# Eight layers on one core: the issue order inside a cross-attention round is rearranged

## The chip, the core and the metric

The kernel runs on one core of one Trainium2 chip. Its engines are TensorE (PE, with PEld for its weight loads), VectorE (DVE), ScalarE (ACT), GpSimd (POOL) and SyncE (SP, which only issues DMAs). They run side by side and meet through semaphores. Each engine takes its own instructions strictly in the order in which the program wrote them, so an instruction that waits holds up everything behind it on that engine. The metric is the device time of the whole program in microseconds (us), lower is better.

## The reference, cut to what matters

The input x is 4 batches of 512 rows of 128 features, the context 4 batches of 77 rows. Eight residual layers follow one another. Three of them are cross attentions with 16 heads, and only these are touched:

```
x = x + L0_xattn(layernorm(x), ctx)   # exp feature maps of queries, keys, values, 16 values per head
x = x + L0_ffn(...)                   # shared and routed experts
x = x + L1_xattn(layernorm(x), ctx)   # softmax(q k / sqrt(8)) v, then Wo
x = x + L1_ffn(...)                   # top-1 routing with a capacity
x = x + L2_xattn(...) ; x = x + L2_ffn(...)
x = x + L3_xattn(layernorm(x), ctx, mask)   # softmax with an extra zero logit, masked keys
x = x + L3_ffn(...)                   # self attention and experts
```

## The kernel before, in words

A unit is one layer of one batch. Units 0 to 3 are the first cross attention (two query blocks of 128 columns each), units 8 to 11 the second and units 20 to 23 the fourth layer's (one query block each, the last with a mask). They are worked through in a pipeline: `run(i)` is round i, and one round holds the queries of unit i + 1, the raw products of unit i, the scores and values of unit i - 1, and the end of unit i - 2.

Each part is a generator that stops after every step. `weave` calls them one step at a time, in the order of a list of numbers between 0 and 1 that stands beside each generator. The number is only a sort key. All five engines call the same `order` with generators of their own and the same lists, so a number moves a step on TensorE and the matching steps on VectorE and ScalarE (and POOL and SP where they have any).

The steps of a round on TensorE, with the names that the text uses, and the PSUM banks in which they write:

- **raw 0 to raw 3** (L581): products of queries and keys, banks 0 to 3, one matmul each per query block. VectorE takes the maximum of all four banks at once (L1624, the *reduce*). Then **mxT** (L604): the maxima are transposed into bank 3, and VectorE copies them (L1637), which the next round's bank 3 waits for.
- **scores 0 to 3** (L630): transposed scores, banks 4 to 7, read by four exponentials on ScalarE (L1286).
- **values 0 to 3** (L617): bank 0, copied out by VectorE (L1666). Values 3 of a unit come in the next round, at the head of its end.
- **finT 0 to 3** (L659): four transposes each, turns in banks 2 and 3, normalised by VectorE (L1687, L1691).
- **finN** (L667): the normalised outputs are transposed back, one group per query block, banks 2 and 3, copied by ScalarE (L1297).
- **outp** (L671 to L677): output projection, bank 2, added into x by VectorE (L1698, the *residual add*).
- **turn** (L571): transposes of the next unit's normalised x, bank 1, copied by ScalarE (L1228). Then **Q** (L579): its query projections, bank 1 and, for two blocks, bank 0, read by ScalarE (L1236, L1238, L1241).

The banks are fixed: a step waits until the engine that read the bank's last content is done with it.

Beside rounds 10 and 11, `route(0)` and `route(1)` are woven in: the routing of the second layer's experts. VectorE takes the layernorm statistics of the finished x (L1525, L1530, L1533), POOL the power (L2216), VectorE normalises (L1538), TensorE transposes the result in bank 1 (L805, called **T**), ScalarE copies it (L1369), TensorE makes the **logits** in bank 1, VectorE picks the expert in a chain of small operations, and TensorE ends with a product over rows (**rank**) in bank 1. Its numbers are n / 20 + 0.4. Steps with numbers above 1 come when everything else of the round has been issued.

The lists before the change, for the steps of TensorE: raw 0.03, 0.25, 0.5, 0.75, mxT 0.95; scores 0.06, 0.31, 0.56, 0.81; values 0 to 2 at 0.38, 0.63, 0.88; the end of the older unit at 0.12 (values 3) and then 0.40, 0.47, 0.54, 0.61 (finT), 0.68 and on (finN, outp), in rounds 10 and 11 at 0.15, 0.20, 0.25, 0.30, 0.35, 0.40; turn 0.62, Q 0.78 and 0.84.

Of the kernel before, what the change touches and what calls it, by code (L numbers as in the profile page):

```python
# [130 lines left out]
def weave(*streams):  # L131


    def time(k):
        s, n = streams[k], at[k]
        if isinstance(s[1], list):
            return s[1][min(n, len(s[1]) - 1)]
        return n / s[1] + (s[2] if len(s) > 2 else 0)

    at, live = [0] * len(streams), set(range(len(streams)))  # L140
    while live:
        k = min(live, key=lambda i: (time(i), i))
        try:
            next(streams[k][0])
            at[k] += 1
        except StopIteration:
            live.remove(k)
# [22 lines left out]
def program(nc, A, out):  # L170
    with ExitStack() as ctx:
# [181 lines left out]
        two = lambda ap: ap.rearrange("p (c n) -> p c n", c=2)  # L353
# [16 lines left out]
        units = [(kind, b) for kind in ("l0x", "l0f", "l1x", "l2x", "l2f", "l3x") for b in range(NB)]  # L370
        att = {"l0x": a0, "l1x": a1, "l3x": a3}
# [139 lines left out]
        def tensor(e, w):  # L511
# [640 lines left out]
            def hook(name, places=()):  # L1152
# [4 lines left out]
                elif name == "experts3":  # L1157
                    banks.only(range(8))

            order(norm, ahead, front, back, tail, prepare, route, capacity, l2_prepare, self_norms, first, second, maxima, third, fourth, tail4,  # L1160
                  route3, place3, experts3, gate, shared, place0, experts0, gather0, hook)


        def scalar(e, w):
# [318 lines left out]
            def experts3():  # L1483
# [15 lines left out]
                def middle(i):  # L1499
# [12 lines left out]
                yield from steps3(up, turn3, middle, lambda i: idle(1))  # L1512

            order(norm, ahead, front, back, tail, prepare, route, capacity, l2_prepare, self_norms, first, second, maxima, third, fourth, tail4,
                  route3, place3, experts3, gate, shared, place0, experts0, gather0, lambda *a: None)


        def vector(e, w):
# [685 lines left out]
            for r in range(4):  # L2204
                m = e.tensor_scalar(SEL[:, r, :], ones[:, :], msk[:, 38 + r:39 + r], None, ALU.mult)
            m.then_inc(*init("sel"))
            order(norm, ahead, front, back, tail, prepare, route, capacity, l2_prepare, self_norms, first, second, maxima, third, fourth, tail4,
                  route3, place3, experts3, gate, shared, place0, experts0, gather0, hook)

# [362 lines left out]
        def order(norm, ahead, front, back, tail, prepare, route, capacity, l2_prepare, self_norms, first, second, maxima, third, fourth, tail4,  # L2572
# [5 lines left out]
            def cross(i):  # L2578
                return 0 <= i < 24 and units[i][0] in att

            def run(i, *more, norm_at=(0.1, 0.3, 0.32, 0.5, 0.55), ahead_at=(0.62, 0.78, 0.84)):


                if i in RING:
                    hook("banks", RING[i])
                first = i in (0, 8, 12, 20)
                streams = []
                if cross(i) and first:
                    streams.append((ahead(i), [0.0, 0.01, 0.02]))
                if i < 24:  # L2590
                    streams.append((front(i), [0.03, 0.25, 0.5, 0.75, 0.95] if cross(i) else FRONT[units[i][0]]))
                if cross(i - 1) and i != 12:
                    streams.append((back(i - 1), [0.06, 0.31, 0.38, 0.56, 0.63, 0.81, 0.88]))
                elif i not in (0, 8, 12):
                    n = BACK[units[i - 1][0]]
                    streams.append((back(i - 1), 2 * n, 0.05) if i == 20 else (back(i - 1), n, 0.2))
                if cross(i - 2) and i not in (12, 13):
                    streams.append((tail(i - 2), [0.12] + [0.15 + 0.05 * n if i >= 10 and i <= 12 else 0.4 + 0.07 * n for n in range(8)]))
                if i < 23 and i != 11:
                    streams.append((norm(i + 1), list(norm_at)))  # L2600
                    if cross(i + 1) and not i + 1 in (8, 20):
                        streams.append((ahead(i + 1), list(ahead_at)))
                weave(*streams, *more)

            weave((prepare(a0), 7), (norm(0), 5))
            for i in range(4):
                run(i)
# [18 lines left out]
            weave(part(23, 36), (gather0(0), [0.2, 0.25, 0.3, 0.35, 0.8]), (prepare(a1), 6),  # L2626
                  (islice(second_rows, 4), [0.45, 0.5, 0.55, 0.9]), (norm(8), [0.81, 0.84, 0.85, 0.97, 0.98]))
            run(8, part(36, 46), (second_rows, [0.28, 0.3]), norm_at=(0.32, 0.37, 0.38, 0.56, 0.6))
            run(9, (gather0(2), [0.01, 0.02, 0.03, 0.04, 0.45]), (gather0(3), [0.06, 0.07, 0.57, 0.58, 0.98]),
                norm_at=(0.5, 0.55, 0.56, 0.75, 0.8), ahead_at=(0.85, 0.93))  # L2630
            hook("l1x0")
            run(10, (route(0), 20, 0.4))
            run(11, (route(1), 20, 0.4))
            weave((back(11), [0.06, 0.31, 0.38, 0.56, 0.63, 0.81, 0.88]), (tail(10), [0.05 * n for n in range(9)]), (route(2), 20, 0.45))
            hook("banks", range(8))
            weave((tail(11), 1))
# [15 lines left out]
            for i in range(19):  # L2652
                b, g = i // 4, i % 4
                streams = []
# [166 lines left out]
```

## Time and profile before

| | |
|---|---|
| median of 3 runs | 1191.08 us (1189.24 to 1193.7) |
| the profiled execution | 1192.22 us, its span 1190.4 us |
| granted TensorE clock, mean | 0.863 |
| PE, DVE, ACT, POOL busy | 79%, 51%, 37%, 19% of the span |

The span is that of the trace, from its first to its last instruction. A row of a timeline begins with its start and its duration in us; a bracket at its end gives the idle time of the engine before it and what ended it. On the time axis of the trace, rounds 1 to 3 begin at about 39, 65 and 96 us, rounds 10 and 11 at 370.5 and 415.8, rounds 22 and 23 at 703.7 and 741.9.

### The profile page before, as it was taken

What the parts mean: (1) busy time and instruction counts of PE and PEld (TensorE: products, weight loads), DVE (VectorE), ACT (ScalarE), POOL (GpSimd) and SP (SyncE); (2) the same over time, 40 slices, a digit from 0 to 9 for tenths busy, and PEclk for the clock granted to TensorE, in tenths of its full rate; (3) what the DMA queues carried; (4) which work ended last, traced back from release to release, by engine and by line L of the source; (5) the groups of instructions that cost most, each with busy time, mean ns of one, the idle gap of its engine ahead of it and who ended that gap; (6) DMA issues with size and microseconds to landing.
All of it is one profiled execution on the core that took longest, in us unless ns stands there. A gap on an engine that the chain in (4) does not pass through costs nothing.

```text
span 1190.4 us, 15395 instructions
## 1 busy us (share of the span) xinstructions
PE 937.2 (79%) x5738; PEld 504.9 (42%) x5738; DVE 609.8 (51%) x1629; ACT 436.5 (37%) x750; POOL 225.6 (19%) x226
## 2 busy tenths in 40 slices
PE   4777875697766687569489888876988898888988
PEld 2333453364333343348266423333333434344756
DVE  5444554333535444435444343347677877773534
ACT  2233423132231223111123232232776766666233
POOL 1100041504233011124321010010000100200344
PEclk9789886799896777679779788897899999999889
DMA  9800001212134300121100100000000000102030
GB/s 296 272 1 1 1 27 44 69 53 66 29 124 142 95 25 21 33 78 34 60 2 7 36 1 1 1 1 1 2 1 2 1 2 2 36 2 68 32 93 15
DMA packets 43248, 52.87 MB, mean 44 GB/s; under 512 B 6078, under 2 KB 32830, under 8 KB 42488
## 3 DMA queue, kind: packets, MB, share of 16 engines
q1 hardware_dynamic: 37864, 42.61, 11.8%
q0 software_dynamic: 5312, 9.29, 2.5%
q8 instruction: 47, 0.77, 0.3%
q14 instruction: 25, 0.20, 0.1%
HBM read 37.45 MB, written 23.26 MB: 51 GB/s over the span
## 4 chain that ended last, share of the span: by engine, by line
PE 57%; DVE 19%; issue 11%; ACT 5%; POOL 3%; DMA 2%; another core or an unknown queue 1%; SPq 1%; POOLq 0%; DVEq 0%; ACTq 0%
PE PS L182 50%; DVE KB L2022 4%; DVE KB L1624 3%; PE PS L659 2%; DVE st L1525 1%; PE PS L1136 1%; DVE Ht L1538 1%; POOL d L2311 1%; DVE OT L1666 1%; DVE X L1875 1%; POOL ve L2216 1%; ACT KB L1432 1%; POOL dbuf L2243 1%; PE PS L778 1%
## 5 line engine op out<-in xcount | busy, mean ns | idle before, releaser
L2022 DVE TENSOR_REDUCE KB<-PS 128x2 fp32r<-128x1024 f32 x128 | 154.5, 1222 | 47.6 <-PE PS L182 46.3
L1286 ACT ACTIVATE PT<-PS 77x512 f32<-77x512 f32 x192 | 98.1, 590 | 176.9 <-PE PS L182 176.6
L182 PE MATMUL PS<-CX 32*77 32x512 f32 (+2 forms) x896 | 131.4, 604 | 18.8 <-DVE OT L1666 7.5
L2216 POOL TENSOR_TENSOR ve<-ve,nh 128x4 f32<-128x4 f32 x40 | 40.9, 1023 | 499.7 <-DVE ve L1533 499.7
L1624 DVE TENSOR_REDUCE KB<-PS 128x16 fp32r<-128x1232 f32 x48 | 69.1, 1440 | 73.6 <-PE PS L182 73.6
L182 PE MATMUL PS<-RA,RB 128*128 x152 | 89.0, 670 | 9.5 <-issue 5.0
L1452 ACT ACTIVATE PT<-PS 128x1024 f32<-128x1024 f32 x74 | 75.5, 1023 | 36.0 <-PE PS L182 32.0
L182 PEld LDWEIGHTS PS<-CX 32*128 32x128 f32 (+1 forms) x896 | 48.4, 197 | 66.4 <-issue 23.0
L182 PE MATMUL PS<-QB,KB 64*128 64x512 f32 x256 | 59.1, 459 | 21.1 <-DVE KB L2022 17.8
L182 PE MATMUL PS<-PT,VB 77*32 77x512 f32 x384 | 58.8, 689 | 16.0 <-DVE KB L1624 12.8
L182 PE MATMUL PS<-KB,QB 64*128 64x512 f32 x256 | 65.8, 515 | 5.2 <-DVE KB L2022 3.2
L182 PE MATMUL PS<-PT,RB 128*32 128x256 f32 x592 | 61.2, 412 | 0.7 <-ACT PT L1452 0.6
L1844 DVE TENSOR_TENSOR OT<-OT,PS 128x256 f32<-128x256 f32 x46 | 19.3, 419 | 70.0 <-ACT OT L1341 58.9
L182 PE MATMUL PS<-KB 32*77 32x512 f32 x192 | 54.8, 1001 | 0.0
L182 PE MATMUL PS<-RB,PT 128*128 128x128 f32 (+2 forms) x352 | 47.8, 293 | 7.0 <-DVE PT L1647 6.2
L182 PE MATMUL PS<-HT,S 128*128 128x512 f32 x56 | 41.9, 847 | 13.7 <-DVE KB L1624 7.7
L182 PEld LDWEIGHTS PS<-RB,PT 128*128 128x128 f32 (+2 forms) x352 | 43.5, 194 | 13.3 <-issue 5.1
L1341 ACT ACTIVATE OT<-PS 128x256 f32<-128x256 f32 x46 | 17.6, 383 | 84.7 <-PE PS L182 62.5
L182 PE MATMUL PS<-RA,PT 128*128 (+1 forms) x304 | 43.7, 291 | 5.6 <-issue 3.2
L2321 POOL DMA_INDIRECT RB<-o,ints x32 | 32.3, 1009 | 65.1 <-DMA o<-CX 56.2
L182 PEld LDWEIGHTS PS<-QB,KB 64*128 64x128 f32 x256 | 25.0, 192 | 44.6 <-DVE KB L2022 29.9
L182 PEld LDWEIGHTS PS<-KB,QB 64*128 64x128 f32 x256 | 25.3, 196 | 43.7 <-issue 28.0
(318 smaller groups left out, 1657.4 us busy)
## 6 DMA issues: line engine op xcount, KB each, us to landing
d<-d SPq DMA_DIRECT2D x2, 1472.0 KB, 10.3
dbuf<-in_c_fill SPq DMA_DIRECT2D x1, 2580.0 KB, 22.9
RB<-d SPq DMA_DIRECT2D x10, 256.0 KB
o<-CX SPq DMA_DIRECT2D x10, 256.0 KB, 2.5
RA<-in_l_w SPq DMA_DIRECT2D x1, 2304.0 KB, 10.3
RB<-d SPq DMA_DIRECT2D x4, 514.0 KB
d<-OT SPq DMA_DIRECT2D x2, 1024.0 KB, 7.0
RB<-in_l_w SPq DMA_DIRECT2D x1, 2048.0 KB
```

The costliest lines, as they stand in the source:

```text
L182: return e.matmul(o, l, r, start=first, stop=last, skip_group_check=True)
L659: m = e.transpose(PS[:, k, 128 * hg:128 * hg + 128], outputs_at(key, hg)[:, 128 * j:128 * j + 128], ident[:, :])
L778: m = e.transpose(PS[:, k, 128 * c:128 * c + 128], hid0[i % 3][:, 128 * c:128 * c + 128], ident[:, :])
L1136: m = e.transpose(PS[:, k, 128 * c:128 * c + 128], slot[i % 3][:, 128 * c:128 * c + 128], ident[:, :])
L1286: e.activation(slot[s][0:NK, :], PS[0:NK, 4 + j, :], ACT.Exp, bias=0.0, scale=a.scale).then_inc(*expd(i, r, j))
L1341: e.activation(hid0[i % 3], PS[:, banks.of(d0e, "h", i), 0:256], ACT.Silu).then_inc(*a0e("s", i))
L1452: e.activation(exps[p].rearrange("p (a n) -> p a n", a=2), PS[:, k:k + 2, :], ACT.Exp, bias=0.0, scale=a4.scale).then_inc(*expd("s", s, c, ...
L1624: e.tensor_reduce(o, PS[:, 0:4, 0:308].rearrange("p i (r k) -> p i r k", k=NK), AX, ALU.max).then_inc(*rmax(i, t))
L1844: e.tensor_tensor(P, P, PS[:, banks.of(d0e, "h", i), 256:512], ALU.mult).then_inc(*d0e("h", i))
L2022: e.tensor_reduce(o, PS[:, k:k + 2, :], AX, ALU.max).then_inc(*rmax("s", s, t, p2))
L2216: e.tensor_tensor(ve[:, 8 * par + 4:8 * par + 8], ve[:, 8 * par:8 * par + 4], nh[:, :], ALU.pow).then_inc(*rstd(*key))
L2321: e.indirect_dma_start(G0[b][n][:, 128 * t:128 * t + 128], None, o0[b // 2], bass.IndirectOffsetOnAxis(ap=ints[:, c:c + 1], axis=0), bound ...
```

## The change

Only numbers in the lists change. In the rounds with two query blocks, TensorE's order from raw 2 on was: raw 2, finT 2, scores 2, finT 3, turn, values 1, finN 0, raw 3, finN 1, Q 0, scores 3, outp, Q 1, values 2, mxT. It becomes: raw 2, scores 2, turn, values 1, finT 2, finT 3, raw 3, scores 3, Q 0, values 2, finN 0, Q 1, finN 1, mxT, outp. With one block (rounds 22 and 23) it becomes: raw 2, scores 2, turn, values 1, finT 2, finT 3, raw 3, scores 3, Q, values 2, finN, mxT, outp, where before outp stood behind raw 3. In rounds 10 and 11 finT 2 and 3 move from before scores 1 to behind it, and outp stays ahead of raw 2; `route` starts 0.11 later, so that T comes behind values 1 and the logits behind raw 3, and two more of VectorE's small steps fall behind the round's last copy. Rounds 1, 9 and 21, which have no older unit to end, only change places of scores 3, Q and values 2 (in round 9 of turn and values 2). The weaves by hand that follow rounds 3, 11 and 23 keep their lists.

```
-            def run(i, *more, norm_at=(...), ahead_at=(0.62, 0.78, 0.84)):
+            def run(i, *more, norm_at=(...), ahead_at=(0.62, 0.82, 0.89)):
...
-                    streams.append((back(i - 1), [0.06, 0.31, 0.38, 0.56, 0.63, 0.81, 0.88]))
+                    streams.append((back(i - 1), [0.06, 0.31, 0.38, 0.56, 0.63, 0.81, 0.84]))
...
-                    streams.append((tail(i - 2), [0.12] + [0.15 + 0.05 * n if i >= 10 and i <= 12 else 0.4 + 0.07 * n for n in range(8)]))
+                    two = att[units[i - 2][0]].nq == 2
+                    if 10 <= i <= 12:
+                        at = [0.12, 0.15, 0.2, 0.32, 0.34, 0.4] + ([0.41, 0.46] if two else [0.46])
+                    else:
+                        at = [0.12, 0.4, 0.44, 0.66, 0.7, 0.86] + ([0.9, 0.97] if two else [0.97])
+                    streams.append((tail(i - 2), at))
...
-            run(10, (route(0), 20, 0.4))
-            run(11, (route(1), 20, 0.4))
+            run(10, (route(0), 20, 0.51))
+            run(11, (route(1), 20, 0.51))
```

## Rows read from the trace of the kernel before

**Rows 1.** The page, busy time, share and instructions of each engine:
```profile
PE 937.2 (79%) x5738; PEld 504.9 (42%) x5738; DVE 609.8 (51%) x1629; ACT 436.5 (37%) x750; POOL 225.6 (19%) x226
```
**Rows 2.** The page, the chain that ended last, shares of the span by engine:
```profile
PE 57%; DVE 19%; issue 11%; ACT 5%; POOL 3%; DMA 2%; another core or an unknown queue 1%; SPq 1%; POOLq 0%; DVEq 0%; ACTq 0%
```
**Rows 3.** PE's waits, whole span (line, waited for: us, times, longest us):
```profile
PE PS L182 <- DVE KB L1624: 27.6, 17, 8.8
...
PE PS L659 <- DVE KB L1624: 9.2, 6, 1.5
...
PE PS L667 <- DVE KB L1624: 3.1, 2, 1.5
```
**Rows 4.** Timeline of PE, round 2:
```profile
75.32 1.89 PE L182 MATMUL PS<-CX 32*128 32x154 f32 x16
78.75 0.98 PE L659 MATMUL PS<-ident,OT 128*128 128x128 f32 x4 [1.53 <-DVE KB L1624]
...
80.66 1.43 PE L182 MATMUL PS<-KB 32*77 32x512 f32 x4
...
87.86 0.66 PE L667 MATMUL PS<-ident,ON 128*128 128x128 f32 x4 [1.54 <-DVE KB L1624]
...
96.14 2.00 PE L182 MATMUL PS<-CX 32*128 32x154 f32 x23 [0.23 <-DVE CX L1666]
```
**Rows 5.** Timeline of DVE, round 2 and the head of round 3:
```profile
74.43 0.69 DVE L1666 COPY CX<-PS 128x512 f32<-128x512 f32 x1 [0.70 <-PE PS L182]
...
75.95 0.42 DVE L1691 TENSOR_TENSOR ON<-PS,den 128x256 f32<-128x256 f32 x1
77.25 1.44 DVE L1624 TENSOR_REDUCE KB<-PS 128x16 fp32r<-128x1232 f32 x1 [0.88 <-PE PS L182]
78.61 1.11 DVE L1538 TENSOR_SCALAR Ht<-X,mv,ve 128x128 f32<-128x128 f32 x4
...
97.56 1.44 DVE L1624 TENSOR_REDUCE KB<-PS 128x16 fp32r<-128x1232 f32 x1 [0.88 <-PE PS L182]
```
**Rows 6.** Timeline of ACT, round 2, a copy behind finN:
```profile
88.55 0.60 ACT L1297 ACTIVATE OC<-PS 128x512 f32<-128x512 f32 x1 [3.08 <-PE PS L667]
```
**Rows 7.** Timeline of PE, end of round 3:
```profile
118.02 1.10 PE L182 MATMUL PS<-CX 32*77 32x512 f32 x8
...
119.28 2.05 PE L182 MATMUL PS<-S,OC 128*128 128x128 f32 x16
...
122.75 0.60 PE L519 MATMUL PS<-ident,RB 128*128 128x128 f32 x4
```
**Rows 8.** Timeline of PE, end of round 1:
```profile
55.52 2.07 PE L182 MATMUL PS<-HT,S 128*128 128x512 f32 x2 [1.56 <-DVE KB L1624]
...
63.38 1.07 PE L182 MATMUL PS<-PT,VB 77*32 77x512 f32 x8 [1.42 <-ACT CX L1236]
```
**Rows 9.** Timeline of PE, rounds 10 and 11:
```profile
397.16 1.09 PE L805 MATMUL PS<-ident,PT 128*128 128x128 f32 x4 [4.38 <-DVE PT L1538]
398.93 1.11 PE L571 MATMUL PS<-ident,Ht 128*128 128x128 f32 x4 [0.69 <-ACT S L1369]
399.98 1.94 PE L182 MATMUL PS<-PT,VB 77*32 77x512 f32 x8
...
415.23 0.38 PE L182 MATMUL PS<-rt,tri 128*128 128x32 f32 x2 [2.86 <-DVE prev L1916]
...
437.50 1.09 PE L805 MATMUL PS<-ident,RY 128*128 128x128 f32 x4 [2.30 <-DVE RY L1538]
```
**Rows 10.** Timeline of DVE, round 10, the routing's normalisation:
```profile
394.65 2.36 DVE L1538 TENSOR_SCALAR PT<-X,mv,ve 128x128 f32<-128x128 f32 x4
```
**Rows 11.** Timeline of PE, behind round 23:
```profile
774.57 1.06 PE L182 MATMUL PS<-PT,VB 77*32 77x512 f32 x8 [0.23 <-DVE OT L1666]
```
**Rows 12.** Windows: us, busy of PE, PEld, DVE, ACT, POOL, PEclk, DMA share, GB/s:
```profile
117.40:122.80 5.40, 5.37 (x45) 3.37 (x46) 1.09 (x2) 2.64 (x5) 0.00 (x0) 1.00 0.01 3
...
758.20:760.60 2.40, 2.40 (x14) 0.61 (x12) 0.72 (x3) 0.00 (x0) 0.00 (x0) 0.50 0.00 0
```

More of the change, by code:

```diff
@@ L2579, in cross, with run @@
                 return 0 <= i < 24 and units[i][0] in att
-            def run(i, *more, norm_at=(0.1, 0.3, 0.32, 0.5, 0.55), ahead_at=(0.62, 0.78, 0.84)):
+            def run(i, *more, norm_at=(0.1, 0.3, 0.32, 0.5, 0.55), ahead_at=(0.62, 0.82, 0.89)):
                 if i in RING:
```

## The prediction, on record before the result

> **What bounds the kernel now.** I read the page first: TensorE is busy for 79% of the span, VectorE for 51%, ScalarE for 37% [rows 1]. The chain that ended last runs through TensorE for 57% and VectorE for 19% [rows 2]. So TensorE's order is the bound, broken by short waits on VectorE. The list of TensorE's waits names them: behind the reduce (L1624) it waited 9.2 us in six finT, 3.1 us in two finN and 27.6 us in 17 others, of which one of 8.8 us stands in round 9 behind a gather DMA [rows 3]. Then I walked through one round on each engine's timeline. In round 2 raw 2 is followed at once by finT 2, which writes a bank that the reduce of raw 2 is reading: 1.53 us idle. Behind raw 3 finN 1 does the same: 1.54 us [rows 4]. The reduce itself takes 1.44 us [rows 5]; the scores, in banks 4 to 7, need none of it. The windows show a second price: the clock is 0.50, the lower level (1.2 GHz), in the 2.4 us behind such a wait in round 23, and 1.00 (2.4 GHz) at the dense end of round 3 [rows 12].
>
> **The change, round by round.** No arithmetic, load or DMA is added or taken away. On SP only the store of x inside route moves, and no later step of SP waits on rounds 10 and 11. On POOL, the power of route falls behind the row addition of the next unit in round 10, which I count there. All else is waits. Ends are given as low and high, mostly the two clock levels.
>
> *Round 2.* Up to raw 2 nothing moves; its reduce begins at 77.25 [rows 5]. Scores 2 now run beneath it: 1.3 us at the upper level (118.02 to 119.28) [rows 7], 2.4 at the lower (79.7 to 82.1) [rows 4]. Turn comes next and needs the layernorm that VectorE ends at 79.72 [rows 5], so a part of the old wait stays. Turn 0.6 (the shape of L519) [rows 7], values 1 1.07 [rows 8]: 81.4. VectorE copies values 1 from there, and TensorE does finT 2 and 3 beneath. In the old round the pair finT 0 and 1 stood just so before raw 2, with 2.82 us from the copy's start to the next reduce (74.43 to 77.25, the second normalisation ending at 76.37 between) [rows 5]. So the reduce of raw 3 begins at 84.2, where it was at 86.4 (it ended as finN 1 began, 87.86 [rows 4]). Scores 3 run until 85.5, Q 0 (1.0, half of the 2.07 at the lower level [rows 8]) from 85.7, values 2 until 87.75, finN 0 until 88.4, Q 1 behind the copy of values 2 until 89.5, finN 1 until 90.1. ScalarE has Q 1's read first (0.7) and then its copy of finN 1 (0.60 [rows 6]), until 90.9; mxT writes the same bank and waits 0.8 us. MxT ends at 91.6, outp (2.05 [rows 7]) at 93.6, the residual add (counted at the copy's 0.69 [rows 5]) at 94.3; the third matmul of the next raw 0 needs that bank. Its reduce begins near 95.1, before at 97.56 [rows 5]: 2.5 us saved, 1.0 to 3.0.
>
> *Round 3* has no turn and no Q. The same walk: scores 2 end as the reduce does, values 1 follow without a wait, raw 3 ends 3.2 us sooner, and mxT and outp end at 119.8, where L519 of the next weave stood at 122.75 [rows 7]. Saved 3.0, 2.0 to 3.6.
>
> *Rounds 1 and 21* only swap scores 3 with Q. In round 1 the 1.56 us before Q 0 and the 1.42 us before values 2 go [rows 8]; a wait of 0.7 for the copy of values 2 comes before Q 1, and the last copy (0.69) before the next raw 0 is no longer covered. Scores 3 from 54.0 (2.4), Q 0, values 2, the copy, Q 1, mxT 0.6 and the copy 0.7: next raw 0 at 63.5, before at 65.3. Saved 1.8, 1.5 to 2.5; in round 21, with one Q, 1.0, 0.5 to 1.8.
>
> *Round 10.* Finishing unit 8, finT 2 and 3 stand behind scores 1, without the 1.5 us, and outp ends 1.8 us sooner. Then the order of turn, values 1 and T decides. T waited 4.38 us for the routing's normalisation, and turn (1.11, after 0.69) and values 1 (1.94) came behind it [rows 9]; now they fill that wait. T itself comes at 396.5 to 397.6 (before 397.16), its statistics being behind the reduce now, and the power behind POOL's addition. Raw 3 needs T's copy (0.6), and starts 4.4 to 5.8 us sooner. Behind it the logits wait for the reduce (1.45, as Q did before). The chain of VectorE's small steps to the rank product is two steps longer behind the last copy, 0.45 us more wait than the 2.86 [rows 9]. Saved 4.0, 2.3 to 5.4. In the Trainium skill, GPSIMD Engine Reference (its table of specifications), POOL's memory interfaces are shared with VectorE, with contention for VectorE instructions that use both ports. The row agrees: the normalisation beside POOL's addition took 2.36 us [rows 10], an equal layernorm 1.11 [rows 5]. By that rule it falls to some 1.2 here, since the addition is over before the power; without it T comes 1.1 us later, which lies in my range.
>
> *Round 11.* Outp ends some 2.3 us sooner, but the statistics now stand behind the reduce of raw 2, so T stays at 437.5 [rows 9]. Values 1 are ahead of it (1.94 saved behind it), the copy of T (0.6) is exposed, and the chain is 0.45 longer. Saved 1.0, from a loss of 0.9 to 2.2.
>
> *Rounds 22 and 23.* Two 1.53 us waits go in each, before finT 2 and before outp (they are in rows 3). In round 23 values 1 wait for nothing but the reduce, and raw 3 comes 1.8 to 3.2 us sooner (scores 2 at the lower or upper level). Behind it the work is the same, without the wait (1.53) and with finN (0.66 [rows 4]): 0.9 more, and up to 1.4 if scores 3 get the upper level. Values 3 of the next weave stood at 774.57 [rows 11]. Saved 4.5, 2.6 to 5.7. Round 22 has turn and Q, and the residual add before the next raw 0: 3.2, 1.8 to 4.2.
>
> *Rounds 0, 8, 9, 20*: nothing. In 0 and 20 the order on TensorE stays; in 9 values 2 cover a wait of turn, but ScalarE's exponentials set Q either way; in 8 one expert step changes places with Q, within 0.5 us either way, and the gather wait of 8.8 us stands behind it [rows 3].
>
> Sum: 1.8 + 2.5 + 3.0 + 4.0 + 1.0 + 1.0 + 3.2 + 4.5 = 21.0 us. The low ends make 10.8, the high ones 28.4. What follows each group (gates, capacity, self attention) hangs on x through TensorE and VectorE, so I pass the gain on whole. The profiled execution took 1192.22 us with a span of 1190.4, 1.1 us above the median, which makes no difference to a saving: 1191.1 - 21.0 = 1170.
>
> **The rivals.**
> - *The clock comes back too.* Each wait taken away also takes the lower level behind it. For it: 0.50 in the 2.4 us behind the wait of round 23, 1.00 where there is none [rows 12]. Against it: T, rank and turn still wait, and rounds 10 and 11 are mostly at the lower level around T. Then all high ends hold: 1191 - 28 = 1163. The Trainium skill, TensorE: Matmul & The Clock Gate (A second HAM failure mode: psum-queue depth-cycling), says that short idles between groups that cycle through PSUM make the clock go back and forth. By it this rival is the likely one; the trace agrees in rows 12.
> - *New waits, lower level.* The low ends hold, above all in round 11: 1180. For it: in rounds 10 and 11 the steps that now fill the gaps stood at the lower level (values 1.94 us there [rows 9], 1.07 in round 1 [rows 8]).
> - *The wait changes its place.* Raw 3 now stands right behind finT 3, and waits for two normalisations of 0.7 us; the copies of finN and the residual add stand at the round's end with nothing beneath them. If these take back all but 0.5 us in each of the six rounds that end a unit: 1188. Against it: raw 2, which stands just so behind finT 1 before the change too, has no idle time ahead of it in its row [rows 4].
> - *Slower.* The end of a round becomes one uncovered chain: finN, ScalarE's copy, outp, residual add, next raw 0: 0.66 + 0.60 + 2.05 + 0.69 = 4.0 us [rows 4, 6, 7, 5]. ScalarE must first finish four exponentials and Q's reads. If its queue runs over 3 us late at that point, each of the six rounds pays 4.0 and what it loses on ScalarE, against 3.1 of waits saved: 6 x 1.4 = 8 more, 1199. Against it: ScalarE is busy for 37% [rows 1], and scores 3, which feed it, come sooner.
>
> **How the numbers follow.** My sum 0.52; the clock 0.12; low ends 0.20; wait moved 0.09; slower 0.07. The predicted time is that of the likeliest, 1170. The range 1160 to 1183 holds the sum, the low ends and most of the clock's case. A change under 0.5% (6 us) can hardly be told from none here. Faster by more: 0.52 + 0.12 + 0.20 and a little of the fourth, 0.86. Within: the rest of the fourth and 0.01 of the slower, 0.08. Slower: 0.06.
>
> **What would show it.** In TensorE's waits, finT and finN behind the reduce gone from 12.3 us to under 1. In the timeline of round 2, scores 2 right behind raw 2, and turn ended by the layernorm. From the first reduce of round 2 to that of round 3 27.8 us, and rounds of some 41 us for 10, 35 for 11, 28 for 23. The forecast is wrong if raw 3 waits over 2 us behind finT 3, if the next raw 0 waits over 1.5 us for the residual add, or if T in round 10 or 11 comes later than before by more than a microsecond.

## The result, and the profile after

| | before | after |
|---|---|---|
| median | 1190.26 us (1185.6 to 1196.95, 10 runs) | 1158.0 us (1152.23 to 1167.16, 10 runs) |
| the profiled execution, its span | 1192.22 us, 1190.4 us | 1166.7 us, 1164.9 us |

The ratio is 0.9739 (95% interval 0.9702 to 0.9777), some 31 us faster, with the interval from 26.5 to 35.5. The forecast was 1170, its range 1160 to 1183: the direction was right, the size too small, and the time lies below the range. The profiled execution of after is one of its longest, so the two spans differ by only 25.5 us.

The page of after, busy time of the engines and shares of the chain that ended last:
```profile
PE 925.8 (79%) x5738; PEld 505.7 (43%) x5738; DVE 609.7 (52%) x1629; ACT 437.5 (38%) x750; POOL 225.6 (19%) x226
...
PE 57%; DVE 19%; issue 12%; ACT 4%; POOL 3%; another core or an unknown queue 2%; DMA 2%; SPq 1%; POOLq 0%; DVEq 0%; ACTq 0%
```
The shares answer to [rows 1, 2] and are nearly the same: TensorE is still the bound. What moved is its busy time, 937.2 to 925.8 us, for the same 5738 matmuls. No work went away, so 11.4 of the 25.5 us are matmuls that ran faster, the first sign that the clock pays more of the gain than I had counted. The mean clock of the whole span hardly shows it: 0.863 before, 0.865 here, and 0.875 in a second execution of the same program (after_again below).

TensorE's waits in after, whole span (line, waited for: us, times, longest us):
```profile
PE PS L182 <- DVE KB L1624: 15.8, 19, 1.6
PE PS L571 <- DVE Ht L1538: 13.1, 9, 2.7
...
PE PS L604 <- ACT OC L1297: 1.6, 2, 0.8
...
PE PS L659 <- DVE KB L1624: 0.9, 2, 0.4
```
These answer to [rows 3]. FinT behind the reduce fell from 9.2 to 0.9 us, and finN (L667) behind it is gone from the list: 12.3 to 0.9. Turn behind the layernorm (L571) rose, from 10.3 us in 7 waits to 13.1 in 9. The entry of 27.6 us is 15.8, but its one wait of 8.8 us behind the gather is now listed as an issue wait of 8.9, so 3.0 us of it went. New is mxT behind ScalarE's copy, 0.8 us each time.

The timeline of PE in after, round 2 (start, duration, engine, line, operation; the bracket is the idle time before it and what ended it):
```profile
69.66 2.51 PE L182 MATMUL PS<-CX 32*128 32x154 f32 x23
71.60 0.80 PE L182 MATMUL PS<-KB 32*77 32x512 f32 x3
...
74.20 0.63 PE L571 MATMUL PS<-ident,Ht 128*128 128x128 f32 x4 [1.55 <-DVE Ht L1538]
...
75.76 1.09 PE L659 MATMUL PS<-ident,OT 128*128 128x128 f32 x8
76.78 2.51 PE L182 MATMUL PS<-CX 32*128 32x154 f32 x23
...
85.53 0.66 PE L604 MATMUL PS<-ident,KB 128*128 128x128 f32 x4 [0.83 <-ACT OC L1297]
...
88.75 1.40 PE L182 MATMUL PS<-CX 32*128 32x154 f32 x18 [0.32 <-DVE X L1698]
```
Scores 2 now stand right behind raw 2. Turn waits 1.55 us, and it waits for the layernorm; raw 3 follows finT 3 without any idle time, mxT waits 0.83 and the next raw 0 0.32. The order and the waits are those of the round as the prediction walked it. From reduce to reduce the round takes 27.69 us, forecast 27.8.

The windows of before, rounds 1, 2, 3, 10, 11, 21, 22, 23, each from its first reduce to the next round's (round 3 to L519; 11 and 23 to values 3 of the next weave). Columns: us, busy time of PE, PEld, DVE, ACT, POOL with instruction counts, granted clock, DMA share, GB/s:
```profile
40.50:67.20 26.70, 19.84 (x153) 8.40 (x148) 10.70 (x21) 9.92 (x19) 2.29 (x2) 0.77 0.66 204
67.30:97.50 30.20, 24.45 (x200) 12.22 (x196) 14.60 (x31) 11.12 (x21) 2.28 (x2) 0.92 0.00 1
97.60:122.70 25.10, 19.96 (x172) 9.92 (x165) 13.50 (x30) 9.37 (x18) 1.02 (x1) 0.93 0.00 1
373.10:417.20 44.10, 29.67 (x160) 15.09 (x163) 20.76 (x66) 10.29 (x21) 3.89 (x4) 0.73 0.50 149
417.20:452.20 35.00, 27.27 (x154) 13.02 (x147) 16.36 (x46) 9.48 (x19) 5.65 (x6) 0.74 0.07 21
677.70:707.30 29.60, 25.72 (x161) 9.16 (x162) 13.54 (x26) 9.57 (x23) 4.13 (x3) 0.85 0.00 1
707.30:743.90 36.60, 31.29 (x173) 13.15 (x175) 14.82 (x39) 10.16 (x23) 2.29 (x2) 0.81 0.00 1
743.90:774.60 30.70, 26.37 (x168) 10.84 (x166) 12.18 (x23) 9.12 (x21) 0.00 (x0) 0.89 0.00 1
```
The same windows of after:
```profile
41.40:61.90 20.50, 15.21 (x155) 6.64 (x151) 10.80 (x22) 10.03 (x19) 2.29 (x2) 1.00 0.78 249
61.90:89.60 27.70, 22.41 (x204) 12.21 (x198) 14.52 (x32) 11.12 (x21) 2.29 (x2) 1.00 0.00 1
89.60:111.30 21.70, 18.14 (x172) 9.99 (x165) 13.83 (x30) 9.26 (x18) 1.02 (x1) 1.00 0.01 2
361.10:402.30 41.20, 29.97 (x167) 15.69 (x163) 20.20 (x66) 10.80 (x21) 3.90 (x4) 0.71 0.54 160
402.30:438.00 35.70, 25.47 (x152) 12.40 (x147) 16.50 (x45) 9.60 (x19) 5.65 (x6) 0.79 0.06 20
666.50:690.90 24.40, 22.05 (x161) 8.54 (x162) 13.59 (x27) 9.59 (x23) 4.12 (x3) 1.00 0.00 1
690.90:719.20 28.30, 25.88 (x173) 11.44 (x175) 14.78 (x38) 10.14 (x23) 2.30 (x2) 1.00 0.01 1
719.20:743.90 24.70, 23.64 (x167) 10.12 (x163) 11.92 (x22) 9.20 (x21) 0.00 (x0) 1.00 0.00 1
```
Together the eight rounds take 258.0 us before and 224.2 after, 33.8 less. TensorE's busy time in them falls from 204.6 to 182.8 (the sums of the second column), 21.8 us, and its idle time by 12.0. Six of the eight rounds went from a granted clock of 0.77 to 0.93 up to 1.00; rounds 10 and 11 stand at 0.71 and 0.79, where they had 0.73 and 0.74. So between these two traces about a third of the gain is waits, and two thirds are the same matmuls at the upper level. A part of that belongs to the one execution of before: round 21, untouched, stands at 1.00 in the trace of l0_only below. Against the same rounds of runs that leave them alone (l1_only for rounds 1 to 3, l0_only for the others) 30.3 us go, 17.2 of them busy time and 13.1 idle, so somewhat over half of the gain is the clock.

The stretches between these rounds, whose order hardly changed, are 8.4 us longer in this execution of after: +0.9 ahead of round 1, -0.6 from round 3 to round 10, +3.0 from round 11 to round 21, +5.2 behind round 23. That is 33.8 less 8.4, the 25.5 of the spans (rounded). Two executions of one program differ by nearly as much: from round 3 to round 10 after takes 249.7 us and after_again 242.2, so a single trace doesn't tell whether it belongs to the change. Round 9 lies in that stretch, and the prediction put it at nothing: it takes 31.5 us before, 34.1 in after and 32.1 in after_again.

### The profile page after: what moved, and what is told of

Read it like the earlier page. It is cut to its first block, busy times and chain, and to the rows that moved or that the text cites. A ratio compares the mean times of both kernels' runs of the same rounds, so it can differ in the third digit from the quotient of the medians.

```text
span 1164.9 us, 15397 instructions
## 1 busy us (share of the span) xinstructions
PE 925.8 (79%) x5738; PEld 505.7 (43%) x5738; DVE 609.7 (52%) x1629; ACT 437.5 (38%) x750; POOL 225.6 (19%) x226
## 3 DMA queue, kind: packets, MB, share of 16 engines
q1 hardware_dynamic: 37864, 42.61, 12.1%
## 4 chain that ended last, share of the span: by engine, by line
PE 57%; DVE 19%; issue 12%; ACT 4%; POOL 3%; another core or an unknown queue 2%; DMA 2%; SPq 1%; POOLq 0%; DVEq 0%; ACTq 0%
PE PS L182 49%; DVE KB L2022 4%; DVE KB L1624 3%; PE PS L659 2%; DVE Ht L1538 1%; DVE st L1525 1%; PE PS L1136 1%; POOL ve L2216 1%; POOL d L2311 1%; DVE OT L1666 1%; POOL dbuf L2243 1%; ACT KB L1432 1%; DVE ON L1691 1%; PE PS L778 1%
## 5 line engine op out<-in xcount | busy, mean ns | idle before, releaser
L182 PE MATMUL PS<-CX 32*77 32x512 f32 (+2 forms) x896 | 123.7, 557 | 17.0 <-DVE OT L1666 6.8
L182 PE MATMUL PS<-RB,PT 128*128 128x128 f32 (+2 forms) x352 | 50.5, 305 | 5.7 <-DVE PT L1647 4.8
L182 PEld LDWEIGHTS PS<-RB,PT 128*128 128x128 f32 (+2 forms) x352 | 46.2, 205 | 12.8 <-DVE PT L1647 6.1
L182 PE MATMUL PS<-KB 32*77 32x512 f32 x192 | 50.2, 885 | 0.0
L182 PE MATMUL PS<-HT,S 128*128 128x512 f32 x56 | 39.6, 803 | 11.3 <-DVE KB L1624 4.0
L182 PEld LDWEIGHTS PS<-QB,KB 64*128 64x128 f32 x256 | 26.2, 201 | 44.2 <-DVE KB L2022 28.7
L182 PEld LDWEIGHTS PS<-KB,QB 64*128 64x128 f32 x256 | 26.2, 203 | 44.0 <-issue 28.6
## 6 DMA issues: line engine op xcount, KB each, us to landing
d<-d SPq DMA_DIRECT2D x2, 1472.0 KB, 10.3
```

What stands on the lines that cost most here:

```text
L182: return e.matmul(o, l, r, start=first, stop=last, skip_group_check=True)
```

## The experiments

Two theories stood against each other, and the expectations are written in their terms. **Waits**: the gain is the idle time that the new order takes away. **Clock**: each wait taken away also takes away a stretch at the lower level behind it, so that the gain is about twice the idle time. A third question was where the gain comes from, layer by layer. Eight kernels ran in two groups, each beside runs of the kernel before: 1193.17 us (1184.86 to 1197.86, 17 runs) in the first, 1191.07 (1188.25 to 1196.09, 11 runs) in the second.

**One layer at a time.** Three kernels use the new lists in one layer alone:
```diff
+                new = i <= 3          # l0_only; l1_only: 8 <= i <= 11; l3_only: i >= 20
+                ahead_at = ahead_at or ((0.62, 0.82, 0.89) if new else (0.62, 0.78, 0.84))
...
-                    streams.append((back(i - 1), [0.06, 0.31, 0.38, 0.56, 0.63, 0.81, 0.88]))
+                    streams.append((back(i - 1), [0.06, 0.31, 0.38, 0.56, 0.63, 0.81, 0.84 if new else 0.88]))
```
The list of `tail` is chosen in the same way, and `route` starts at 0.51 in l1_only alone.

The first cross attention (l0_only):

> The new lists in rounds 1 to 3 alone, everything else as before. Theory of the waits (the change saves the waits that it takes away and nothing more, as in the prediction's sum): 7.3 us faster. Theory of the clock (each of these waits was also followed by a stretch at TensorE's lower level, and both go): 11 to 13 us faster, as the lead over the kernel before in the traces grows by 11.9 us between the first raw products of round 1 and the transposes behind round 3; the granted clock of rounds 1 to 3 then reads 0.95 or more, before 0.81 to 0.94.

Measured: 1183.19 us, ratio 0.9905 (0.9884 to 0.9926), 11.3 us and at least 8.8. The waits alone don't reach that, the clock does. Its three rounds are 9.8 us shorter than in l1_only, which leaves them alone. The clock that I expected there came in one of them: 0.92, 1.00 and 0.93.

The second (l1_only):

> The new lists in rounds 8 to 11 alone, with the later start of the routing. Prediction's sum: 5.0 us faster. What the trace after shows instead, and what both theories expect now: between 1 us slower and 1 us faster, since the routing's transposes still wait over 2 us, the logits wait for the reduce of raw 3, and the clock of these rounds stays near the lower level.

Measured: 1186.48 us, ratio 0.9939 (0.991 to 0.9969), 7.3 us and at least 3.7. The expectation missed. It was taken from the profiled execution of after, where round 10 takes 41.2 us at a clock of 0.71; in the trace of l1_only it takes 39.4 at 0.78, where an unchanged one takes 44.2. Round 11 is 35.6, a loss of some 0.6. The prediction's own sum for the two, 5.0, fits these 4.2 us better than what I read from that one trace; the other 3 us of the median are not in these rounds. What brought the gain of round 10 is seen under swap_only.

The fourth layer's (l3_only):

> The new lists in rounds 20 to 23 alone. Theory of the waits: 8.7 us faster, as in the prediction's sum. Theory of the clock: 16 to 21 us faster, the granted clock of rounds 21 to 23 at 0.97 or more (before 0.79, 0.82, 0.90). With the two other parts the sum should come to the whole change, some 31 us, if the three do not act on one another.

Measured: 1173.01 us, ratio 0.9839 (0.981 to 0.9868), 19.2 us, in the clock theory's range, but its trace bears out less. The clock of rounds 21 to 23 is 0.93, 0.89 and 1.00, not 0.97 or more, and the three are 12.0 us shorter than in l0_only. A part of the rest stands where this kernel is still the one of before: from round 3 to round 10 it takes 243.8 us, l0_only 248.1 and before 250.3. The three parts make 37.8, the whole change 31 to 34; with intervals of 2.5 to 3.6 us on each part they just add up within what is measured.

These three give something else: a round that a kernel leaves alone shows what it takes by itself. Round 21 takes 26.2 us in l0_only and l1_only, where the profiled execution of before shows 29.6. So some 3.4 us of the 5.2 between the two traces belong to that one execution. The window of l0_only, round 21:
```profile
670.10:696.20 26.10, 22.22 (x161) 8.34 (x160) 13.48 (x25) 9.58 (x22) 4.12 (x3) 1.00 0.00 1
```
The old order stands at 1.00 here. What the change takes from round 21, 1.8 us, is nearly all idle time.

**The waits filled, the order kept** (filler). The order of before stays, and TensorE's waits are filled with thirteen groups of four products that nothing reads, written into the score banks:
```diff
+            def fill(i):
...
+                for j in range(4):
+                    mm(e, PS[0:NK, 4 + j, 0:384], a.km[32 * j:32 * j + 32, b, 0, :], queries_at(i)[32 * j:32 * j + 32, 0, 0:384], True, True)
```
It is called ahead of finT 2 in six rounds, of the second finN in two, of outp in two rounds of the fourth layer, and of the first Q of units 2, 11 and 22.

> The kernel before, its order untouched, with 13 times four products thrown away (32 rows by 384 columns, into the score banks, written over by the next scores) put into the waits: ahead of finT 2 in six rounds, of finN 1 in two, of outp in two, of Q in rounds 1, 10 and 21. Nothing is taken away, TensorE has some 1 us more work at each place, and ends each wait no sooner. Theory of the clock: 6 to 14 us faster than before, the granted clock of rounds 21 to 23 and 1 to 3 above 0.93. Theory of the waits: no change or up to 5 us slower, since some products outlast the wait.

Measured: 1179.98 us, ratio 0.989 (0.986 to 0.992): 13.1 us faster than before, with more work and no step moved. Idle time alone can't explain that. The windows of filler, rounds 3, 10, 22 and 23:
```profile
97.10:120.70 23.60, 19.75 (x188) 9.95 (x181) 13.55 (x30) 9.37 (x18) 1.02 (x1) 1.00 0.00 1
369.20:415.90 46.70, 34.98 (x174) 17.79 (x178) 20.98 (x66) 10.28 (x21) 3.89 (x4) 0.64 0.46 141
706.80:740.20 33.40, 29.72 (x189) 12.33 (x191) 14.80 (x38) 10.13 (x23) 2.30 (x2) 0.90 0.01 1
740.20:767.70 27.50, 24.79 (x180) 10.28 (x175) 12.12 (x23) 9.09 (x21) 0.00 (x0) 1.00 0.00 1
```
In round 23 there are two fills, 16 matmuls, more than before (the trace shows 180 and 168), and 1.6 us less busy time (26.37 to 24.79): the clock rose from 0.89 to 1.00, and the round is 3.2 us shorter. Rounds 3 and 22 gain in the same way. Round 10 shows the limit: its other waits (values 3, T and rank: 1.70, 4.37 and 2.72 us) were not filled, the clock fell to 0.64, and the extra products only cost. My expectation of a clock above 0.93 held in rounds 3, 21 and 23, and missed in 1, 2 and 22 (0.89, 0.92 and 0.90). The profiled execution is the longest of the five, and its eight rounds are 5.5 us shorter than those of the runs that leave them alone; where the rest of the 13.1 lies this trace doesn't show. The timeline of PE in filler, round 23, shows how the lower level went:
```profile
752.32 0.89 PE L182 MATMUL PS<-CX 32*77 32x384 f32 x8
753.93 0.66 PE L672 MATMUL PS<-ident,CX 128*128 128x128 f32 x4 [0.72 <-DVE KB L1641]
754.52 1.10 PE L182 MATMUL PS<-CX 32*77 32x512 f32 x8
```
The fill takes 0.89 us of the wait and leaves 0.72 idle. The scores behind it take 1.10 us per group, their duration at the upper level; in before, behind an idle time of 1.53, the same row took 2.00, and so it did in l0_only and l1_only.

**The whole change again** (after_again), as the base of the second group, without an edit:

> The changed kernel as it is, timed beside the other runs of this call so that they can be set against it: 1158 us, 0.974 of the kernel before, as measured.

Measured: 1157.33 us, ratio 0.9718 (0.9688 to 0.9747). Its rounds 1, 2, 3, 22 and 23 repeat those of after within 0.1 us, and so does round 21; round 10 takes 39.1 instead of 41.2.

**The new order with idle time put back** (idle_again). In rounds 2, 3, 22 and 23 scores 2 and scores 3 wait for the reduce, which they don't need:
```diff
+                    if r >= 2 and i + 1 in (2, 3, 22, 23):
+                        w.wait_ge(*rmax.at(i + 1, r))
```

> The changed kernel in its new order, but in rounds 2, 3, 22 and 23 scores 2 and scores 3 must wait for the reduce of raw 2 and raw 3, which nothing needs: the idle time is back, the order is not. Theory of the waits (idle time costs its own length, less what turn, values 1 and Q would have waited anyway): 0.3 + 1.3 + 1.3 + 2.3 us ahead of scores 2 and some 5.6 us ahead of scores 3, 11 us slower than the changed kernel, some 1169. Theory of the clock (a stretch at the lower level follows): 18 to 24 us slower, 1176 to 1182, with a granted clock of 0.93 or less in rounds 2, 3, 22 and 23 (now 1.00 in each).

Measured: 1179.61 us, 22.3 more than after_again: the clock theory's price, twice that of the waits. The windows of idle_again, rounds 2, 3, 22 and 23:
```profile
62.70:96.80 34.10, 27.82 (x204) 13.74 (x198) 14.70 (x32) 11.04 (x21) 2.29 (x2) 0.80 0.00 1
96.80:124.00 27.20, 21.23 (x172) 10.31 (x165) 13.98 (x30) 9.26 (x18) 1.02 (x1) 0.87 0.01 1
698.50:731.00 32.50, 27.42 (x173) 11.95 (x175) 14.82 (x38) 10.16 (x23) 2.29 (x2) 0.95 0.00 1
731.00:765.10 34.10, 29.97 (x164) 12.01 (x159) 12.08 (x22) 9.20 (x21) 0.00 (x0) 0.75 0.00 0
```
The four rounds grow from 102.4 us in after to 127.9. TensorE's busy time in them grows from 90.1 to 106.4, 16.4 of the 25.5 us; 9.1 are idle time. So the split of the gain appears again, with the sign turned round. One number missed: round 22 has a clock of 0.95, where I had expected at most 0.93 in each. The timeline of PE in idle_again, round 2, shows the sequence:
```profile
73.85 1.10 PE L182 MATMUL PS<-CX 32*77 32x512 f32 x8 [1.53 <-DVE KB L1626]
...
76.05 1.94 PE L182 MATMUL PS<-PT,VB 77*32 77x512 f32 x8
...
83.61 2.00 PE L182 MATMUL PS<-CX 32*77 32x512 f32 x8 [1.53 <-DVE KB L1626]
85.97 2.08 PE L182 MATMUL PS<-HT,S 128*128 128x512 f32 x2
```
Right behind the first wait scores 2 still take 1.10, and values 1 are then at 1.94, the lower level; behind the second wait scores 3 and Q are at the lower level as well (2.00 and 2.08, where the upper level gives 1.10 and 1.13).

**The swap at the end of the round alone** (swap_only). In before's lists only scores 3, Q and values 2 change places; finT, finN, outp and route stay:
```diff
-            def run(i, *more, norm_at=(0.1, 0.3, 0.32, 0.5, 0.55), ahead_at=(0.62, 0.78, 0.84)):
+            def run(i, *more, norm_at=(0.1, 0.3, 0.32, 0.5, 0.55), ahead_at=(0.62, 0.82, 0.89)):
-                    streams.append((back(i - 1), [0.06, 0.31, 0.38, 0.56, 0.63, 0.81, 0.88]))
+                    streams.append((back(i - 1), [0.06, 0.31, 0.38, 0.56, 0.63, 0.81, 0.84]))
```

> Of the change only the places of Q and values 2 (Q at 0.82 and 0.89, values 2 at 0.84); the end of the older unit and the routing stand as before. Theory of the waits: rounds 1 and 21 bring 2.8 us, the others nothing, since finT 2 and finN still follow the raw products: 3 us faster. Theory of the clock: 6 to 9 us faster, most of it in round 1, which lost 5 to 6 us in the traces of the changed kernel and of the one with the new lists in rounds 1 to 3 alone.

Measured: 1178.56 us, ratio 0.9883 (0.9855 to 0.991), 12.5 us between the medians. That is more than either theory gave, though the clock theory is the nearer. The windows of swap_only, rounds 1, 10 and 22:
```profile
42.40:63.20 20.80, 16.57 (x157) 7.13 (x151) 10.77 (x22) 9.93 (x19) 2.29 (x2) 0.92 0.74 237
365.00:405.40 40.40, 27.37 (x158) 14.70 (x162) 20.79 (x66) 10.29 (x21) 3.90 (x4) 0.81 0.54 163
692.40:724.20 31.80, 26.48 (x173) 12.30 (x175) 14.81 (x38) 10.18 (x23) 2.30 (x2) 0.95 0.00 1
```
Round 1 takes 20.8 us, nearly what it takes in after (20.5); round 22 gains 4.8, though finT and finN wait as long in this kernel as before (9.2 and 3.1 us). So the smallest edit of the change, which my sum priced at 1.8 us in round 1 and 1.0 in round 21, gives over a third of the gain.

Two rounds on which the expectation didn't count, 10 and 22, hold most of the excess. In round 10 Q stood right behind raw 3 and waited 1.55 us for its reduce; with scores 3 ahead of it that wait is gone, and the round takes 40.4 us instead of 44.2. T still waits 4.37 there. So 3.7 us, of the 3 to 5 that the whole change brings in round 10, come without a step of the routing moved.

Round 22 gains 3.1 of its 4.8 us ahead of finT 2, where no step moved: raw 1 and scores 1 at its head take 0.80 and 1.10 us where they took 1.41 and 2.01, and scores 2 take 1.10 behind the same wait of finT, 1.53 us, behind which they took 2.00 before. The head of the round is no sure gain. In l3_only the order and the waits from raw 3 of round 21 to this raw 1 are those of swap_only, and raw 1 takes 1.41 and scores 1 2.00 again. What set the level at these places no run here tells.

**Rounds 10 and 11 with a list for the routing** (route_early). The statistics come as soon as the residual add is done, the logits ahead of raw 3, the chain beneath raw 3 and scores 3:
```diff
-            run(10, (route(0), 20, 0.51))
-            run(11, (route(1), 20, 0.51))
+            route_at = [0.46, 0.47, 0.48, 0.62, 0.64, 0.7, 0.72, 0.73, 0.76, 0.765, 0.77, 0.775, 0.78, 0.805, 0.806, 0.82, 0.85, 0.851, 0.852]
+            run(10, (route(0), route_at), ahead_at=(0.62, 0.87))
+            run(11, (route(1), route_at))
```

> The changed kernel with numbers of its own for the routing in rounds 10 and 11: statistics straight behind the residual add and ahead of the reduce of raw 2, T behind values 1, logits ahead of raw 3, VectorE's picks straight behind the reduce of raw 3, the rank product behind values 2 and ahead of Q. If these rounds are bound by the routing's chain: T comes 1.5 to 2 us sooner, the logits' wait for the reduce (1.55) gives way to one for ScalarE's copy (0.7), and the waits of 3.2 and 3.3 us before the rank products go, 8 to 10 us faster than the changed kernel, some 1149, 0.966 of the kernel before. Rival: the chain is as long inside the round, raw 3 now waits for the logits and ScalarE's exponentials for the picks, and it is within 2 us of the changed kernel.

Measured: 1145.26 us, ratio 0.9613 (0.9577 to 0.9648), 12.1 us less than after_again and the fastest version here. The timeline of PE in after, rounds 10 and 11: T, logits and rank product of round 10, then T and rank product of round 11:
```profile
382.44 1.09 PE L805 MATMUL PS<-ident,PT 128*128 128x128 f32 x4 [2.29 <-DVE PT L1538]
...
387.17 1.88 PE L182 MATMUL PS<-gates,S 128*128 128x8 f32 x8 [1.55 <-DVE KB L1624]
...
399.50 0.61 PE L182 MATMUL PS<-rt,tri 128*128 128x32 f32 x2 [3.17 <-DVE prev L1916]
...
422.51 1.10 PE L805 MATMUL PS<-ident,RY 128*128 128x128 f32 x4 [2.90 <-DVE RY L1538]
...
437.08 0.61 PE L182 MATMUL PS<-rt,tri 128*128 128x32 f32 x2 [3.31 <-DVE prev L1916]
```
The windows of route_early, the same two rounds:
```profile
354.00:390.00 36.00, 28.18 (x164) 15.47 (x165) 21.11 (x66) 10.44 (x21) 5.98 (x6) 0.76 0.62 186
390.00:417.10 27.10, 21.13 (x149) 11.13 (x141) 16.33 (x48) 9.50 (x19) 3.59 (x4) 0.92 0.07 22
```
In route_early T waits for nothing in round 10 (turn ahead of it waits 2.10) and 0.16 us in round 11, the logits 0.69 and 0.75, the rank products 1.64 and 1.62. Round 11 falls from 35.7 to 27.1 us, the largest gain of any round here; 4.3 of it are busy time (25.47 to 21.13), at a clock of 0.92 instead of 0.79. What the change had cost in round 11, and more, was recovered by where the routing stands.

## Why the prediction was right or wrong

| round | 1 | 2 | 3 | 10 | 11 | 21 | 22 | 23 | sum |
|---|---|---|---|---|---|---|---|---|---|
| forecast saving, us | 1.8 | 2.5 | 3.0 | 4.0 | 1.0 | 1.0 | 3.2 | 4.5 | 21.0 |
| its high end | 2.5 | 3.0 | 3.6 | 5.4 | 2.2 | 1.8 | 4.2 | 5.7 | 28.4 |
| between the two traces | 6.2 | 2.5 | 3.4 | 2.9 | -0.7 | 5.2 | 8.3 | 6.0 | 33.8 |
| busy part of it | 4.6 | 2.0 | 1.8 | -0.3 | 1.8 | 3.7 | 5.4 | 2.7 | 21.8 |

The third and fourth lines are differences of the two sets of windows above. With round 21 at the 1.8 us that the other executions give (26.2 to 24.4), the third line sums to 30.4, close to the measured 31, and the busy part of round 21 falls to 0.2.

**What held.** The bound (TensorE's order), the waits named and how far they fall (12.3 to 0.9 us, forecast under 1), the walks of rounds 2 and 3, and the new small waits: 0.83 for mxT (forecast 0.8), 0.32 for the residual add, none before raw 3. Of the three signs that would have made the forecast wrong none came: T stands 21.4 us behind the round's first reduce in round 10 (24.1 before) and 20.2 in round 11 (20.3 before). The rank product waits 3.17 and 3.31 us, forecast 2.86 [rows 9] and 0.45 more.

**What came near by luck.** From raw 0 on, rounds 10, 11 and 23 took 42.3, 37.6 and 27.1 us, forecast 41, 35 and 28. For round 10 the saving of 4.0 was of the right size (2.9 in after, 5.1 in after_again against l0_only), but not by the path that I walked. Raw 3 starts 8.2 us sooner behind the round's first reduce, more than the 4.4 to 5.8 of the walk; turn (1.57), T (2.29) and the logits (1.55) wait all the same, and what follows the logits is at the lower level (scores 3 2.00 us, Q 2.08, values 2 1.94). And swap_only gets 3.7 of it without the routing. Round 11 lost 0.7 where I had a gain of 1.0.

**The step that failed** is a term of the sum: the level of the clock in rounds 1, 22 and 23. The three were forecast at 1.8, 3.2 and 4.5 us, 9.5 together, and gained 19.8 against the runs that leave them alone. Their idle time fell by 8.8 us, near the forecast; the other 11.0 are busy time, and that is what the sum had left out. It is about the size of the whole miss, 21 against 31. In the walk of round 1 I counted scores 3 at 2.4 us and each Q at the 2.07 of the old row [rows 8], as if the new order left the level where it was. The timeline of PE in after, end of round 1, shows raw 3 with scores 3, and Q 0 and Q 1:
```profile
53.42 1.67 PE L182 MATMUL PS<-CX 32*128 32x154 f32 x24 [0.81 <-DVE OT L1666]
54.50 0.81 PE L182 MATMUL PS<-KB 32*77 32x512 f32 x4
55.79 1.13 PE L182 MATMUL PS<-HT,S 128*128 128x512 f32 x2 [0.47 <-DVE KB L1624]
...
58.73 1.12 PE L182 MATMUL PS<-HT,S 128*128 128x512 f32 x2 [0.82 <-DVE OT L1666]
```
Raw 3 and scores 3 together end within 1.9 us, and a Q takes 1.13: the whole round is at 1.00. Even my high end for round 1, 2.5, holds only the upper level of the steps that move; the round gained 5.5 against unchanged executions (26.0 in l1_only and l3_only) and 6.2 against this trace. In round 22 the high end was 4.2, and 8.3 came; in round 23 5.7, and 6.0 came. The high ends ran to each step's own two levels, and never to a clock that stays up for the whole round. In rounds 2 and 3 my sums are right because there I had walked the moved steps at the upper level (scores 2 at 1.3 us, Q at 1.0). In round 2 it is hardly the waits: 2.0 of its 2.5 us are busy time, and turn, mxT and the next raw 0 wait 2.7 us in place of the two waits that went.

**The rival that came nearest** is "the clock comes back too", 1163 with a chance of 0.12. I held against it that T, rank and turn still wait. That is right for rounds 10 and 11, which stayed at 0.71 and 0.79, but I let it count for rounds that have no T and no rank product. Even this rival was 5 us short, as its price was my high ends. Filler and idle_again show the mechanism from both sides: waits filled without a step moved, 13.1 us faster; waits put back without a step moved, 22.3 slower, with 16.4 us of 25.5 as busy time in the trace. The rule that I had cited for it (the Trainium skill, TensorE: Matmul & The Clock Gate, A second HAM failure mode: psum-queue depth-cycling) agrees with these runs in its direction: short idle times between groups that cycle through PSUM cost throughput beyond their own length.

**The other rivals.** The wait did not change its place: raw 3 behind finT 3 has no idle time. The uncovered end of the round is there as a chain (0.83 and 0.32 us in round 2), but ScalarE is not late, so "slower" had no ground. The low ends hold for round 11 alone, which lost 0.7.

**The normalisation beside POOL.** In after the routing's normalisation of round 10 no longer stands beside POOL's addition, as the timeline of DVE shows:
```profile
380.91 1.38 DVE L1538 TENSOR_SCALAR PT<-X,mv,ve 128x128 f32<-128x128 f32 x4
```
It took 2.36 us [rows 10] and takes 1.38, its first half now beside a copy of POOL (L2237, 0.61 us). In route_early it is again beside the addition, and the same row takes 2.37. The port rule that the prediction weighed (the Trainium skill, GPSIMD Engine Reference, its table of specifications) had given some 1.2: the trace agrees in direction, and the size is 0.2 above that estimate.

**What stays open.** Of the busy time I can say which rounds it lies in, and filler and idle_again show that idle time decides over it, but not how much each single wait carries: the same order and waits stood at either level at the head of round 22. Round 10's clock differs between executions of one program (0.71 in after, 0.77 in after_again, 41.2 and 39.1 us), and no run told why. The intervals of the single layers and of the swap are too wide, and the unchanged stretches too unsteady, to add them up closer than by some 5 us.

## What to carry to other kernels

Inside a pipelined round, order the steps so that each one writes a bank whose reader was done a step ago, and put the step whose banks are free right behind the one that starts a long reader; nothing else was needed for 31 us of 1190 here. Price a wait of the engine that is the bound as its length plus what the work behind it takes longer at the lower clock level; here the second part was about as large as the first, or larger, and the granted clock of a whole round (0.81 against 1.00 in round 22) told which rounds had it to give. Before a number of one round is believed, look at the same unchanged round in a second execution: round 21 stood at 29.6 us in one and at 26.2 in the two runs that left it alone.

## What the runs showed of the hardware

- A wait of some 1.5 us was not always followed by the lower level. Round 2 of after holds an idle time of 1.55 us and is at 1.00 throughout; in idle_again, with two such waits from the reduce, the same round is at 0.80, and the lower level shows first in values 1, behind the scores that the first wait held up. In round 22 scores 2 took 2.00 us behind a wait of 1.53 in before, and 1.10 behind the same wait in swap_only.
- Products that nothing reads were worth their time: 16 more matmuls in round 23, and the round's busy time fell by 1.6 us. In round 10, where three longer waits stay, the same means made it 2.5 us longer (44.2 to 46.7).
- The time of one program spreads by over 1% between executions: 1152.23 to 1167.16 us in after. In two profiled executions of it one stretch that the change hardly touches, from round 3 to round 10, took 249.7 and 242.2 us.
